# Routed results scattered into token order instead of gathered at the end, in an attention plus mixture-of-experts layer

## The edit

A dispatched row is 528 numbers of 16 bits instead of 512. Two of the new ones carry, in two parts that are added, the row of the token-ordered result buffer `y_tok` to which its result belongs; padding rows point behind the tokens. GpSimd writes one part with a memset ahead of each dispatch, and so waits for the dispatch before (on the same half of the double buffer) to land; the second choice of a tile is dispatched one step after the first. For each routed tile GpSimd adds the two parts, converts them, and scatters the tile's two halves to `y_tok` with two indirect DMAs; the plain store on ScalarE's queue is gone, and so is VectorE's `placed`, which worked out the rows to gather. The closing stage's four gathers a job are replaced by two plain loads on SyncE's queue, which start when all scatters have landed. `SPREAD` is dealt anew.

```diff
+ROW = 2 * D + 16
+TAGGED = [(c, t, k) for c in range(NB) for t in range(len(SCATTER)) for k in range(TOPK)]
+TAGGED.sort(key=lambda job: (NPOS * job[0] + SCATTER[job[1]] + job[2], -job[2]))
-SPREAD = ("", "E0 E1", "L0 E2", "L1", "L2 E3", "L3 E4", "L4 E5", "L5 L6", "L7", "L8 L9")
+SPREAD = ("E0", "L0 E1", "L1 E2", "L2 E3", "L3 E4", "L4 E5", "L5", "L6", "L7", "L8 L9")
...
 # SyncE
+                def load_routed(n):
+
+                    s = JOBS[n][0]
+                    if n >= DEEP:
+                        sp.wait_ge(S("routed_added"), n - DEEP + 1)
+                    for k in range(TOPK):
+                        row = 1 + k * NTOK + s * TT
+                        sp.dma_start(yk[n % DEEP][:, k], a["y_tok"][row:row + TT, :].rearrange("(j p) d -> p j d", p=P)
+                                     ).then_inc(S(f"y_in{n % DEEP}"), 16)
...
                 for n in range(DEEP):
                     load_rest(n)
+                for par in range(2):
+                    sp.wait_ge(S(f"y_scattered{par}"), 32 * ((N_ROUTED + 1 - par) // 2))
+                for n in range(DEEP):
+                    load_routed(n)
...
 # GpSimd, front stage
-                def scatter(c, t):
-
-                    pool.wait_ge(S("slots_ready"), c + 1)
-                    for k in range(TOPK):
-                        pool.indirect_dma_start(
-                            a["xg_rows"], bass.IndirectOffsetOnAxis(ap=sl_i[:, c % 2, t, k:k + 1], axis=0),
-                            xnh[:, c % 2, t, :, :].rearrange("p h d -> p (h d)"), None).then_inc(S(f"scattered{c % 2}"), 16)
+                def scatter(c, t, k):
+
+                    if k == 0:
+                        pool.wait_ge(S("slots_ready"), c + 1)
+                    before = 2 * NT * (c // 2) + 2 * t + k
+                    if before:
+                        pool.wait_ge(S(f"scattered{c % 2}"), 16 * before)
+                    pool.memset(xnh[:, c % 2, t, 2 * D:2 * D + 1], float(P * (k * NTILE + NT * c + t))).then_inc(S("tagged"), 1)
+                    pool.wait_ge(S("tagged"), TAGGED.index((c, t, k)) + 5)
+                    pool.indirect_dma_start(
+                        a["xg_rows"], bass.IndirectOffsetOnAxis(ap=sl_i[:, c % 2, t, k:k + 1], axis=0),
+                        xnh[:, c % 2, t, :], None).then_inc(S(f"scattered{c % 2}"), 16)
...
+                    for c, t in due(SCATTER, g - 1):
+                        scatter(c, t, 1)
                     for c, t in due(SCATTER, g):
-                        scatter(c, t)
+                        scatter(c, t, 0)
...
 # GpSimd, routed and closing stages
-                def gather_routed(n):
...
-                    for k in range(TOPK):
-                        for j in range(2):
-                            col = s * 2 * TOPK + j * TOPK + k
-                            pool.indirect_dma_start(yk[slot][:, k, j, :], None, a["y_rows"],
...
+                def scatter_output(h, i):
+
+                    par, slot = i % 2, i % 4
+                    if i >= 1:
+                        wait_apart(pool, S, f"y_scattered{1 - par}", (h + par) * 32)
+                    wait_apart(pool, S, "dest_known", h * 4 + 2 * par + 2)
+                    wait_apart(pool, S, "y_ready", h * 2 + (N_EARLY + par + 1))
+                    for j in range(2):
+                        pool.indirect_dma_start(a["y_tok"], bass.IndirectOffsetOnAxis(ap=dest[:, slot, j:j + 1], axis=0),
+                                                yb[:, par, j, :], None).then_inc(S(f"y_scattered{par}"), 16)
...
                 for n in range(N_SHARED):
                     root(n)
-                    if n + 4 < N_SHARED:
-                        gather_routed(n + 4)
```

More of the change, by code:

```diff
@@ L221, in program @@
         xnf = sb("xnf", [P, 2, D], F32)
-        xnh = sb("xnh", [P, 2, NT, 2, D], F16)
+        xnh = sb("xnh", [P, 2, NT, ROW], F16)
+        line_i = sb("line_i", [P, 1], I32)
         xnT = sb("xnT", [P, 2, 4, 2, P], F16)
@@ L234, in program @@
         eps = sb("eps", [P, 1], F32)
-        zeros_h = sb("zeros_h", [P, 1, 2 * D], F16)
+        blank = sb("blank", [P, 1, ROW], F16)
         ident_b = sb("ident_b", [P, P], BF16)
@@ L287, in program @@
         wts = sb("wts", [P, NE * EW], F16)
-        xg = sb("xg", [P, 2, 2, 2 * D], F16)
+        xg = sb("xg", [P, 2, 2, ROW], F16)
+        dest = sb("dest", [P, 4, 2], I32)
+        dest_f = sb("dest_f", [P, 2, 2], F32)
         b2bc = sb("b2bc", [P, NE * D], F32)
@@ L302, in program @@
         ob = [final(1).rearrange("p (j d) -> p j d", j=2) for _ in range(DEEP)]
-        yrow = sb("yrow", [P, 2, 2 * NTILE], F32)
         st = sb("st", [P, DEEP, 2, 6], F32)
@@ L351, in _ @@
                 load_xT(1)
-                sp.wait_ge(S("zeros_made"), 1)
+                sp.wait_ge(S("blank_made"), 2)
                 for k in range(NE - 1):
-                    sp.dma_start(a["xg_rows"][SPARE + k * TT:SPARE + (k + 1) * TT, :].rearrange("(p j) d -> p j d", j=2),
-                                 zeros_h[:].broadcast_to([P, 2, 2 * D])).then_inc(S("spare_zeroed"), 16)
+                    sp.dma_start(a["xg_rows"][SPARE + k * TT:SPARE + (k + 1) * TT, :].rearrange("(j p) d -> p j d", p=P),
+                                 blank[:].broadcast_to([P, 2, ROW])).then_inc(S("spare_zeroed"), 16)
                 sp.wait_ge(S("w_lo"), 3)
@@ L425, in _ @@
                     row = sp.value_load(keep["ends"][0:1, e:e + 1], min_val=0, max_val=SPARE - TT)
-                    sp.dma_start(a["xg_rows"][bass.ds(row, TT), :].rearrange("(p j) d -> p j d", j=2),
-                                 zeros_h[:].broadcast_to([P, 2, 2 * D])).then_inc(S("ends_zeroed"), 16)
+                    sp.dma_start(a["xg_rows"][bass.ds(row, TT), :].rearrange("(j p) d -> p j d", p=P),
+                                 blank[:].broadcast_to([P, 2, ROW])).then_inc(S("ends_zeroed"), 16)
                 sp.wait_ge(S("ends_zeroed"), 16 * NE)
@@ L433, in _ @@
                     sp.wait_ge(S(f"xnT_stored{u}"), 16 * NB)
-                sp.wait_ge(S("tb"), 15)
+                sp.wait_ge(S("tb"), 14)
                 for par in range(2):
@@ L482, in _ @@
                         load_rest(n + DEEP)
+                        load_routed(n + DEEP)
                 for n in range(DEEP):
@@ L488, in _ @@
                 pool.memset(ident_f[:], 0.0).then_inc(S("made"), 1)
-                pool.memset(zeros_h[:], 0.0).then_inc(S("zeros_made"), 1)
+                pool.memset(blank[:], 0.0).then_inc(S("tagged"), 1)
                 pool.memset(mask_b[:], 0.0).then_inc(S("made"), 1)
@@ L507, in _ @@
                 pool.tensor_copy(ident_h[:], ident_f[:]).then_inc(S("const_ready"), 1)
+                pool.iota(line_i[:], pattern=[[0, 1]], base=1, channel_multiplier=1).then_inc(S("tagged"), 1)
+                pool.memset(xnh[:, :, :, 2 * D:ROW], 0.0).then_inc(S("tagged"), 1)
+                pool.wait_ge(S("tagged"), 3)
+                pool.memset(blank[:, :, 2 * D], float(TOPK * NTOK)).then_inc(S("blank_made"), 1)
+                pool.tensor_copy(blank[:, 0, 2 * D + 1:2 * D + 2], line_i[:]).then_inc(S("blank_made"), 1)
+                pool.tensor_copy(xnh[:, :, :, 2 * D + 1:2 * D + 2].rearrange("p b t o -> p (b t) o"),
+                                 line_i[:].unsqueeze(1).broadcast_to([P, 2 * NT, 1])).then_inc(S("tagged"), 1)
                 hd2 = HD // 2
@@ L549, in norms @@
                     pool.wait_ge(S("var_ready"), k)
-                    pool.tensor_tensor(v[1], v[0], mhalf[:], ALU.pow).then_inc(S("rstd"), 1)
-                    pool.wait_ge(S("rstd"), k)
+                    pool.tensor_tensor(v[1], v[0], mhalf[:], ALU.pow).then_inc(S("norm_steps"), 1)
+                    pool.wait_ge(S("norm_steps"), 4 * k - 3)
                     pool.wait_ge(S("mean_neg"), k)
                     pool.tensor_tensor(vv[:, pair(u), 6], v[1], mv[:, pair(u), 0], ALU.mult).then_inc(S("shift_made"), 1)
-                    pool.tensor_tensor(v[2], v[1], v[1], ALU.mult).then_inc(S("rstd_sq"), 1)
@@ L555, in norms @@
[L555 to L559, removed]
-                    pool.tensor_tensor(v[5], v[4], mhalf[:], ALU.pow).then_inc(S("norms_ready"), 1)
-                def scatter(c, t):
-                    pool.wait_ge(S("slots_ready"), c + 1)
-                    for k in range(TOPK):
-                        pool.indirect_dma_start(
-                            a["xg_rows"], bass.IndirectOffsetOnAxis(ap=sl_i[:, c % 2, t, k:k + 1], axis=0),
-                            xnh[:, c % 2, t, :, :].rearrange("p h d -> p (h d)"), None).then_inc(S(f"scattered{c % 2}"), 16)
+                    pool.tensor_tensor(v[2], v[1], v[1], ALU.mult).then_inc(S("norm_steps"), 1)
@@ new lines, in norms @@
+                    pool.wait_ge(S("norm_steps"), 4 * k - 2)
+                    pool.tensor_tensor(v[3], v[2], mv[:, pair(u), 1], ALU.mult).then_inc(S("norm_steps"), 1)
+                    pool.wait_ge(S("norm_steps"), 4 * k - 1)
```

(82 more changed lines are left out.)

## What the kernel has to compute

```python
normed = hidden_states * jax.lax.rsqrt(var + 1e-08) * norm_weight
shared = jnp.maximum(normed @ sw1 + sb1, 0.0) @ sw2 + sb2
flat = normed.reshape(-1, d)                                  # 4096 x 256
probs = jax.nn.sigmoid(flat @ router_w.T)
scores, idx = jax.lax.top_k(probs, TOPK)                      # 2 of 8
w = scores / (jnp.sum(scores, axis=-1, keepdims=True) + 1e-06)
comb = comb.at[jnp.arange(T)[:, None], idx].add(w)
h = jnp.maximum(jnp.einsum('td,edh->teh', flat, ew1) + eb1[None, :, :], 0.0)
eo = jnp.einsum('teh,eho->teo', h, ew2) + eb2[None, :, :]
routed = jnp.einsum('teo,te->to', eo, comb)
x = _layernorm(x + shared + routed, axis=-1)
```

## Where the time went without the edit

| what | value |
| --- | --- |
| time, median of 3 runs | 1082.74 us (1081.05 to 1084.04) |
| the profiled execution, its own time | 1079.08 us |
| its span in the profile | 1077.3 us |
| busy: PE, PEld, DVE, ACT, POOL | 956.7, 729.1, 603.9, 634.8, 391.5 us |
| POOL busy before 500 us | 289.2 of 500 us |
| PE busy in 930 to 960 us | 21.98 of 30 us |
| gathers of routed rows (L608), 64 | 66.9 us busy |
| dispatch of rows (L566), 64 | 73.2 us busy |

### Profiler output for the unedited kernel

The page is one execution under the profiler, slowest core; times in us unless marked ns, Lnnn a source line. Parts: engine busy times, 40 slices in busy tenths (PEclk is TensorE's granted clock), DMA queues, the critical chain, the costliest instruction groups (busy, mean ns, idle before and its releaser), DMA issues.

```text
span 1077.3 us, 26419 instructions
## 1 busy us (share of the span) xinstructions
PE 956.7 (89%) x9244; PEld 729.1 (68%) x9245; DVE 603.9 (56%) x1179; ACT 634.8 (59%) x1023; POOL 391.5 (36%) x483
## 2 busy tenths in 40 slices
PE   3689998888897887989999999999999999969983
PEld 1244454545454445878888999989898988848862
DVE  7866998797888845662533333333333333316765
ACT  4588996878787875443545454544445454515553
POOL 4554567675758536371031000000000000047873
PEclk9689998999999999999999999999999999979997
DMA  5532444443534358487853111111111111424552
GB/s 192 175 137 100 150 153 164 143 148 128 172 123 162 130 189 288 134 279 280 301 185 107 58 39 58 39 58 40 56 42 49 49 49 41 122 84 137 171 156 73
DMA packets 71625, 138.98 MB, mean 129 GB/s; under 512 B 8192, under 2 KB 37120, under 8 KB 71424
## 3 DMA queue, kind: packets, MB, share of 16 engines
q1 hardware_dynamic: 48896, 93.96, 25.9%
q10 hardware_dynamic: 16512, 27.27, 7.9%
q0 software_dynamic: 6144, 16.79, 4.8%
HBM read 79.79 MB, written 58.20 MB: 128 GB/s over the span
## 4 chain that ended last, share of the span: by engine, by line
PE 55%; POOL 17%; DVE 14%; issue 8%; ACT 4%; another core or an unknown queue 1%; DMA 0%; ACTq 0%; POOLq 0%; DVEq 0%
PE hb L1516 21%; PE yb L1532 20%; POOL wts L608 4%; PE hb L1372 3%; POOL xg_rows L566 2%; PE pv_bank L1310 2%; PE yb L1409 2%; POOL nat L533 2%; PE tr L1392 2%; PE ma L1319 1%; PE slot L1288 1%; POOL rsum L521 1%; POOL nat L540 1%; ACT prob L666 1%; POOL nat L541 1%
## 5 line engine op out<-in xcount | busy, mean ns | idle before, releaser
L823 ACT ACTIVATE hf<-hb,b 128x256 f32<-128x256 f32 x392 | 159.7, 467 | 248.3 <-PE hb L1516 217.6
L1180 DVE TENSOR_TENSOR hh<-hf,hh 128x1024 f16<-128x1024 f32 x98 | 122.0, 1245 | 220.7 <-ACT hh L828 204.7
L1516 PE MATMUL hb<-xgT,wts 128*128 128x256 f16 x1872 | 210.8, 273 | 0.3
L1532 PE MATMUL yb<-wts,hh 128*128 x1872 | 210.7, 273 | 0.0
L608 POOL DMA_INDIRECT wts<-y_rows,keep_rows x64 | 66.9, 1045 | 382.8 <-DMA y_rows<-yb 363.1
L1532 PEld LDWEIGHTS yb<-wts,hh 128*128 128x128 f16 x1872 | 183.1, 98 | 21.2
L1516 PEld LDWEIGHTS hb<-xgT,wts 128*128 x1872 | 181.5, 98 | 21.0 <-issue 0.6
L666 ACT ACTIVATE prob<-slot 128x1024 f32<-128x1024 f32 x160 | 162.2, 1040 | 32.1 <-PE slot L1297 22.8
L828 ACT ACTIVATE hh<-hf 128x1024 f16<-128x1024 f32 x98 | 103.6, 1057 | 3.1
L1319 PE MATMUL ma<-wqkv,xTh 128*128 128x512 f16 (+1 forms) x384 | 81.8, 362 | 16.3 <-DVE xTh L890 10.0
L1288 PE MATMUL slot<-stk 64*128 64x128 f16 (+3 forms) x512 | 65.1, 313 | 32.1 <-DVE stk L1122 11.5
(11 more groups left out here) (171 smaller groups left out, 1392.7 us busy)
## 6 DMA issues: line engine op xcount, KB each, us to landing
stage<-in_w_all SPq DMA_DIRECT2D x36, 512.0 KB
w_split<-chunk_hl SPq DMA_DIRECT2D x36, 512.0 KB
wts<-w_split SPq DMA_DIRECT2D x8, 2048.0 KB
y_rows<-yb ACTq DMA_DIRECT2D x39, 256.0 KB, 2.0
xg<-xg_rows ACTq DMA_DIRECT2D x37, 256.0 KB, 2.7
xTf<-in_xT SPq DMA_DIRECT2D x8, 512.0 KB, 3.7
xin<-in_x SPq DMA_DIRECT2D x8, 512.0 KB
resid<-y SPq DMA_DIRECT2D x16, 256.0 KB
```

What stands on the lines that cost most here:

```text
L823: act.activation(hf[:, c, :], hb[c // 2][:, (c % 2) * TT:(c % 2) * TT + TT], ACT.Relu, bias=bias, scale=1.0 / WS).then_inc(S("relu_done"), 1)
L1180: dve.tensor_tensor(hh[:, par, 1, cs, :], hf[:, cs, :], hh[:, par, 0, cs, :], ALU.subtract).then_inc(S("h_lo"), 1)
L1516: last = pe.matmul(hb[hc // 2][:, (hc % 2) * TT:(hc % 2) * TT + TT], weights(e, c, w, hc * P, P), xgT[:, par, x * DC + c, :], start=(n == ...
L1532: last = pe.matmul(ybank[par][:, j * D:(j + 1) * D], hh[:, par, x, hc, P * j:P * j + P], weights(e, DC + hc * D // CH, w, hc * D % CH, D), ...
```

## Forecast, written ahead of the run

GpSimd was taken to bound the front and the closing stage, PE the routed loop and, with plain loads, the closing stage at best. Sum: 1083 - 24 (closing) + 11 (front) = 1070 us, range 1046 to 1095.

## On the chip

The kernel now needs 4.8% more time.

The changed kernel takes 1135.58 us (median, 1134.39 to 1137.28) against 1083.6 us of the kernel before in the same comparison: ratio 1.048, 95% interval 1.0463 to 1.0498, so 52 us slower. The profiled execution has a span of 1133.6 us, where that of before had 1077.3; that execution of before was itself 4.5 us under its median of this comparison (1079.08 against 1083.6), so the spans differ by 56.3 us where the medians differ by 52.

A forecast was written before the change was run, and what follows sets the result against it.

The forecast's parts named there:

- The front: Front stage, GpSimd's chain: landing waits and memsets cost 2 to 4 us a batch, 16 to 32 over eight; 11 us lost.
- about half is absorbed: Front stage: of the 16 to 32 us lost over eight batches, slack in the order of steps absorbs about half.
- The routed loop: Between front and closing stage: PE stays full and scatters have two tiles' time to land; counted as zero.
- The closing stage: After the routed loop: plain loads replace gathers that let GpSimd set the pace; 24 us gained.
- the best case: Closing stage bound by PE, 18 halves of 5.24 us, 94 us: end near 1044 us, 33 us sooner.
- a PE starved of instructions: Closing stage, around 950 to 963 us: PE idles 1.62 us repeatedly for "issue"; a burst of 4.5 MB loads may cause it too.
- the tail: End of the closing stage: 1 and 9 us added after PE's end near 1034 us, giving 1044 us.
- The strongest case on the other side: Landing waits fully on the front's chain, +36 us; closing stage gives back only 19: 1100 us; chance of slower 0.28.

## Looking back

### Why the prediction was wrong

**The main cause.** The changed kernel is 52 us slower because GpSimd now waits for its own dispatches to land: 99.0 us of standing in 43 waits, none of which existed before. With these waits taken away, and with them the tag of a token's second expert that they protect, the first routed tile started at 521.4 us instead of 580.2, and the kernel took 1073.2 us instead of 1135.6. With the waits and the later second choice alone put into the kernel before, it took 1149.7 us instead of 1079.8. GpSimd does its work in order, so what it prepares for later batches comes late: TensorE waited 40.3 us for its queries and keys, 8.8 before the change and 14.5 without the waits, and another 21.6 us for the first dispatched rows.

**The front: right mechanism, too small by far; this step failed.** The prediction named the wait for landing and the memset, priced them at 2 to 4 us a batch and let half be absorbed: 11 us. Over a batch's eight dispatches that is 0.25 to 0.5 us each, and the prediction names no row for it. Measured, GpSimd stood 99.0 / 8 = 12.4 us a batch for landings, and the front became 77.5 us longer. In the trace 5.4 of a batch's 8 dispatches waited, 2.3 us each: a dispatch took 2.7 us from issue to landing in the median, and 43 of the 64 found the one before still in flight. Near the end of the front single waits reached 6.5 us. The page "DMA: Bandwidth & Descriptors" of the Trainium skill (section on the anatomy of one DMA, GpSimd's path) fits a transfer issued by GpSimd as 2.0 us fixed plus its bytes over 436,000 per us; by that a dispatch of 128 rows of 1056 bytes comes to an estimated 2.3 us. The trace's 2.7 us lies near it, and its longer ones above.

That about half is absorbed was near, but it is no fixed share: with 53.8 us of waits left in the kernel the front was 24.0 us longer than with none (0.45 us for each), and the next 45.2 us of waits added 34.8 (0.77 for each). So the term was mis-sized first of all by the waits, and only then by the slack.

**The order of the second choice: not seen.** The prediction gave no price to sending the second choice one step later. With the waits gone, this alone still cost 16.9 us in the profiled executions and 12.7 in the medians: sent right behind the first choice again, the first routed tile started at 504.5 us and not at 521.4, and the kernel took 1060.5 us and not 1073.2. Part of it is plain: the last dispatch of all had fallen behind an add that waited 10.72 us for a load, and the routed tiles can't start before that dispatch has landed. But 9.6 of the 16.9 us had come in before, as the last batch's first dispatch shows (486.2 against 476.6 us), and no run parts them further. In the changed kernel itself, with its waits, the add ahead of the last dispatch did not wait at all, so what the order costs there stays open.

**Tags, wider rows, memsets: next to nothing once the waits are gone.** What remains of the front with waits and order both put back is 504.5 - 502.7 = 1.8 us. One copy a batch in place of 64 memsets gave 1072.6 us against 1073.2, no measurable difference. Beside the waits they may cost more: the waits and the order alone made the front of the kernel before 65.7 us longer, the whole change 77.5. In the changed kernel GpSimd stood 24.3 us between its memsets and its dispatches, but no run shows that these make the 11.8 us between.

**TensorE's clock: a small part at most.** From 300 to 400 us the mean granted clock (1.0 is the level of 2.4 GHz, 0.5 that of 1.2) fell from 0.97 before to 0.83 after, while PE's busy time there fell from 83.56 to 70.60 us. PE's busy time in the whole run rose by 9.1 us (956.7 to 965.8), far less than 77.5. Without the waits the clock of this stretch was 0.93 and PE busy 83.73 us.

**The routed loop: right.** It was counted as zero. PE took 436.4 us for it before and after, with two scatters a tile in flight.

**The closing stage: right in size, 21.3 us gained where 24 were forecast, but short of the best case for another reason than named.** The prediction saw 33 us at best and held back 9 for a PE starved of instructions. After the change PE has no wait for "issue" there at all, although 18 loads of 256 KB are issued in a burst; in the kernel before these waits fell into the time of the gathers, which suggests a link that no run here isolated. The shortfall of 12 us sits elsewhere, so it is partly luck that 21.3 lies so near 24. How much of the gain is the loads' and how much the new order of the jobs' no run tells either. From its first late output PE took 102.5 us for 18 halves (1016.68 to 1119.15), not 94, because for some tiles ScalarE's turn comes round in 12.63 us, where two halves take 10.48. The rest is the tail: the last add starts 3.9 us after PE's last output, for which 1 was allowed, and the end comes 10.6 us after that start, for which 9 were.

**The sum.** 1083 - 24 + 11 became, in the spans, 1077.3 - 21.3 + 77.5 = 1133.5. The strongest case on the other side, 1100 us, had the right sign and cause, but it counted 36 us for waits that, with the order and the tags, came to 77.5.

### What to carry to other kernels

When a change makes an in-order engine wait for its own DMA, count the waits one by one: landing time minus the work that stands in between, for each, and not one lump a batch. Ask whether the wait is for data that is truly shared: with a buffer of its own for the tag of the second choice there should be nothing to wait for, though no kernel here was built that way with the right tags; and a count shared by unrelated transfers adds waits that no data asks for (leaving those out alone took the kernel from 1135.6 to 1099.3 us). And before an instruction is put one step later, look at what stands ahead of it in its new place: with the landing waits gone the last dispatch still went out 20.9 us later than in the old order, partly because it stood behind an add that waited for a load.

### What the runs showed that was not expected

A dispatch's time from issue to landing is not constant. In the changed kernel the chain shows about 4.4 us for several of them in the middle of the front, and up to 7.83 us near its end, with a median of 2.7:

```profile
244.90 4.34 DMA xg_rows<-xnh,sl_i
...
522.35 7.83 DMA xg_rows<-xnh,sl_i
```

Those entries run from the start of the dispatch on GpSimd to its landing. During the three longest (6.48, 7.66 and 7.83 us, from 444.52, 468.91 and 522.35 us) the core's DMA engines were busy 0.94, 0.91 and 0.91 of the time; but during one of 4.41 us, from 250.04 us, they were busy only 0.11. So a load on the DMA engines goes with the longest and does not account for all. What lengthens them was not tested.
